# Moving the joint query and key projection of one attention forward, and taking out five idle products, in a two-layer transformer block on eight cores

**Profiler page.** The page is one execution under the profiler, slowest core; times in us unless marked ns, Lnnn a source line. Parts: engine busy times, 40 slices in busy tenths (PEclk is TensorE's granted clock), DMA queues, the critical chain, the costliest instruction groups (busy, mean ns, idle before and its releaser), DMA issues.

```text
span 277.7 us, 6304 instructions; the slowest of 8 cores (273.8 to 277.7 us)
## 1 busy us (share of the span) xinstructions
PE 258.2 (93%) x2387; PEld 217.2 (78%) x2387; DVE 188.6 (68%) x474; ACT 158.3 (57%) x309; POOL 62.2 (22%) x70
## 2 busy tenths in 40 slices
PE   5696989999999989899999999999999999999992
PEld 4475878988988889768887876778788777989992
DVE  2589988997877668698999954468887213164224
ACT  2230358463652664668337767994234999993440
POOL 6384153441543323341000001310000003001000
PEclk9889799999999999999999999999999999999997
DMA  4999797000000000056100000243300000000000
GB/s 98 226 274 269 177 292 235 1 4 1 0 2 2 0 2 0 2 167 175 40 2 19 2 19 2 78 117 99 90 4 20 21 2 2 2 0 20 2 0 19
DMA packets 15117, 17.28 MB, mean 62 GB/s; under 512 B 2080, under 2 KB 10672, under 8 KB 15088
## 3 DMA queue, kind: packets, MB, share of 16 engines
q1 hardware_dynamic: 14288, 16.50, 21.5%
q10 hardware_dynamic: 800, 0.39, 0.5%
HBM read 14.00 MB, written 2.36 MB: 59 GB/s over the span
## 4 chain that ended last, share of the span: by engine, by line
PE 76%; DVE 10%; ACT 4%; DMA 3%; issue 3%; POOL 2%; ACTq 1%; DVEq 0%; POOLq 0%
PE up_bank L1074 13%; PE down_bank L1093 10%; PE value_bank L1093 9%; PE score L1074 6%; PE value_bank L992 5%; PE score L925 5%; PE small L857 3%; PE score L1026 3%; DMA wv<-in_L_attn_Wv 3%; PE score L1040 3%; PE value_bank L985 2%; PE score L912 2%; DVE pm L1285 2%; PE small L849 2%; PE score L966 2%
## 5 line engine op out<-in xcount | busy, mean ns | idle before, releaser
L602 ACT ACTIVATE probs<-score 128x1024 f32<-128x1024 f32 x48 | 47.8, 1025 | 15.8 <-PE score L966 11.6
L1074 PE MATMUL up_bank<-hidT,w 128*128 128x256 f32 x176 | 46.9, 389 | 1.2 <-ACT half_up L577 0.8
L724 POOL TENSOR_TENSOR rstd<-ve,half 128x2 f32<-128x2 f32 x12 | 8.6, 720 | 147.5 <-DVE ve L1225 147.4
L577 ACT ACTIVATE half_up<-up_bank,half_b 128x256 f32<-128x256 f32 x64 | 27.0, 476 | 24.2 <-PE up_bank L1074 21.9
L1325 DVE TENSOR_REDUCE most<-score 128x4 f32<-128x1024 f32 x32 | 38.1, 1222 | 3.7 <-PE score L1026 2.3
L1074 PEld LDWEIGHTS up_bank<-hidT,w 128*128 128x128 f32 x176 | 30.2, 190 | 6.8 <-ACT half_up L577 2.2
L1093 PE MATMUL down_bank<-w,hT 128*128 128x128 f32 x256 | 32.9, 277 | 0.0
L1093 PE MATMUL value_bank<-w,hT 128*128 128x128 f32 x256 | 32.8, 277 | 0.0
L1093 PEld LDWEIGHTS down_bank<-w,hT 128*128 128x128 f32 x256 | 31.1, 192 | 1.5 <-issue 0.2
L1093 PEld LDWEIGHTS value_bank<-w,hT 128*128 128x128 f32 x256 | 30.9, 192 | 1.1
L1406 DVE SCALAR_TENSOR_TENSOR hT<-tanh_up,half_up 128x512 f32<-128x512 f32 x32 | 22.7, 715 | 3.8 <-ACT tanh_up L585 2.9
(11 more groups left out here) (173 smaller groups left out, 412.1 us busy)
## 6 DMA issues: line engine op xcount, KB each, us to landing
w<-in_L_ffn_w SPq DMA_DIRECT2D x2, 1024.0 KB, 11.1
w<-in_L_ffn_We SPq DMA_DIRECT2D x2, 1024.0 KB, 11.2
by_head<-halves SPq DMA_DIRECT2D x8, 256.0 KB, 2.6
ks<-by_head SPq DMA_DIRECT2D x12, 128.0 KB, 2.8
qs<-by_head SPq DMA_DIRECT2D x12, 128.0 KB, 2.9
qs<-mostT SPq DMA_DIRECT2D x4, 128.0 KB, 2.7
rows<-in_rows SPq DMA_DIRECT2D x1, 448.0 KB, 5.2
rows<-in_rows SPq DMA_DIRECT2D x1, 320.0 KB, 8.1
```

Source lines behind the costliest of these rows:

```text
L577: last = act.activation(half_up[:, i % 2, ft % 2, :], src, ACT.Identity, scale=0.5, bias=half_b1[:, at])
L602: act.activation(probs[:, x % KEPT, :], src[:, :], ACT.Exp, scale=SCALE).then_inc(probs_ready.sem, 1)
L1074: last = pe.matmul(hidden_bank(i)[:, (ft % 2) * L:(ft % 2 + 1) * L], w1[:, layer_of(f), e, ft * P:(ft + 1) * P], hidT[:, f % B, :], start= ...
```

**Starting point.**

| What | Value |
|---|---|
| median of 3 runs | 280.25 us (280.02 to 281.51) |
| profiled execution | 279.48 us, span 277.7 us on the slowest core (273.8 to 277.7) |
| TensorE busy | 258.2 us, 93% |
| VectorE busy | 188.6 us, 68% |
| ScalarE busy | 158.3 us, 57% |
| GpSimd busy | 62.2 us, 22% |
| chain that ended last | PE 76%, DVE 10%, ACT 4%, DMA 3%, issue 3% |
| exponentials (128x1024) | 48, mean 1025 ns |

**Reference program.**

```python
x = L0_attn_hidden_states                      # (16, 256, 128)
xn = layernorm(x)
x = x + L0_attn(xn) + L0_ffn(xn)               # relative attention; mixture of 8 experts, top 2
xn = layernorm(x)
x = x + L1_attn(xn) + L1_ffn(xn)               # attention; a block with its own attention and 8 experts, top 2

def L1_attn(x):                                # 16 heads of 8; L1_ffn's own attention is alike
    q, k, v = x @ Wq.T + bq, x @ Wk.T + bk, x @ Wv.T + bv
    probs = softmax(q * 8 ** -0.5 @ k.T)       # per head
    return (probs @ v) @ Wo.T + bo

def L1_ffn(x):
    out1 = layernorm(x + attention(x), g1, b1) # weights Wq, Wk, Wv, Wo without a bias on q, k, v
    gate, chosen = top2(softmax(out1 @ Wr))
    acc = sum(gate[e] * (gelu(out1 @ We1[e] + be1[e]) @ We2[e] + be2[e]) for e in chosen)
    return layernorm(out1 + acc, g2, b2)
```

**Modification.** The tensor list runs `qk.4` right behind `turn_x.3` (the transposition of the second sequence) and `turn_values.9`, instead of between `score.12` and `score.13`. `high.4` on ScalarE and `low.4` on VectorE move to match: `high.4` behind `take_x.3`, `low.4` between `norm_x.3` and `bias1.3`. `fill.5`, five idle products between `qk.5` and `most.16`, is taken out. Only the three lists change.

```diff
   # "tensor"
-        down.30 turn_most.3 down.31 score.4 score.5 turn_values.8 values.9 score.6 score.7 values.10 turn_x.3
-        turn_values.9 score.8 score.9 values.11 v.4 turn_values.10 fill.2 turn_values.11 values.12 turn_ao.2 score.10
-        score.11 turn_values.12 o.2 fill.1 score.12 qk.4 score.13 values.13 score.14 score.15 turn_hid.2 values.14
-        turn_values.13 logits.2 turn_values.14 up.32 v.5 values.15 fill.4 up.33 turn_values.15 qk.5 fill.5 most.16
+        down.30 turn_most.3 down.31 score.4 score.5 turn_values.8 values.9 score.6 score.7 values.10 turn_x.3 turn_values.9 qk.4 score.8 score.9 values.11 v.4 turn_values.10 fill.2 turn_values.11 values.12 turn_ao.2 score.10
+        score.11 turn_values.12 o.2 fill.1 score.12 score.13 values.13 score.14 score.15 turn_hid.2 values.14
+        turn_values.13 logits.2 turn_values.14 up.32 v.5 values.15 fill.4 up.33 turn_values.15 qk.5 most.16
   # "scalar"
-        exp.20 exp.21 take_values.9 exp.22 exp.23 take_values.10 take_x.3 exp.24 take_values.11 exp.25 take_v.4
-        take_values.12 take_ao.2 exp.26 exp.27 exp.28 high.4 exp.29 take_values.13 exp.30 take_hid.2 take_values.14
+        exp.20 exp.21 take_values.9 exp.22 exp.23 take_values.10 take_x.3 high.4 exp.24 take_values.11 exp.25 take_v.4
+        take_values.12 take_ao.2 exp.26 exp.27 exp.28 exp.29 take_values.13 exp.30 take_hid.2 take_values.14
   # "vector"
-        split_most.3 add.15 var_x.3 divide.8 norm_x.3 bias1.3 divide.9 divide.10 divide.11 divide.12 add_o.2 var_x1.2
-        norm_x1.2 low.4 divide.13 take_logits.2 divide.14 router.2 take_v.5 compare.2 divide.15 choose.2 take_most.16
+        split_most.3 add.15 var_x.3 divide.8 norm_x.3 low.4 bias1.3 divide.9 divide.10 divide.11 divide.12 add_o.2 var_x1.2
+        norm_x1.2 divide.13 take_logits.2 divide.14 router.2 take_v.5 compare.2 divide.15 choose.2 take_most.16
```

**Predicted.** Bound: mostly TensorE, with short waits for ScalarE and VectorE. VectorE's order, less 0.5 us back at the projection's old place, gives +2.4 us at the hand-over; some 0.6 from the idle products leaves +1.8: 282.0 us, range 280.0 to 283.6.

**Effect.** New time over old: 1.0109, so slower.

The changed kernel takes 282.65 us (median; before, measured beside it, 280.02 us). The ratio to the kernel before is 1.0109, with a 95% interval of 1.0072 to 1.0147: slower by about 3.0 us (1.09% of 280.02); the two medians alone differ by 2.63 us. Ratios and mean spans leave out the few slow runs: one of the nine of the kernel before took 312.83 us, and in one of 311.81 us timed beside the experiments the cores of one die had a mean clock of 0.82 to 0.87. The profiled execution took 282.97 us; the spans of its cores lie between 276.8 and 281.2 us, on the slowest core, core 5, 281.2 us.

The account below looks back on a forecast made before the run.

Parts of the forecast that it names:

- the direction and the mechanism: VectorE's group 9: low parts ahead of three additions and the division delay TensorE's next transposition of values 2.9 us; kernel slower.
- The rival that the forecast named: VectorE's delay lands on slack between groups; projection's 1.13 and idle products' 1.35 us return: 279.0 us; no separate chance given.
- what the old place gives back: Projection's old place, where it filled a wait for exponentials of 1.03 us each: 0.5 of its 1.13 us returns.
- the idle products are worth less than their length: Hand-over: the next expert product then waits for the GELU, shifted to 190.25, so only some 0.6 of 1.35 us returns.
- the earlier copies: Hand-over: they buy nothing, since the copies were already there when the idle products ended.
- the wait for the division: Group 9: division ends near 173.0, so TensorE's next transposition of values, at 170.09 before, starts some 2.9 us later.

**Why the time went up, and by more than the sum said.**

**The main cause.** The move put VectorE's low parts ahead of work that was ready, and TensorE waited for that work. With only VectorE's step put back behind the bias additions and a division, the kernel took 279.89 us and was slower than the original by 0.37% (0.07 to 0.66%) instead of 1.09%. The stretch from TensorE's transposition of the second sequence to its first expert product behind the hand-over (where the second sequence's attentions take over from the first's) took 21.58 us instead of 24.16 (original: 20.92). What follows the stretch, 89.2 us, did not change. The stretch adds up as follows, each difference between two kernels that differ in the step named alone:

| Step | Stretch, us | Difference |
|---|---|---|
| original | 20.92 | |
| idle products taken out | 20.36 | -0.56 |
| projection and high parts moved, low parts behind additions and division | 21.58 | +1.22 |
| low parts moved ahead of the additions, waits filled with idle products so that the clock holds | 23.19 | +1.61 |
| those fillings taken out again (the changed kernel, mean of 8 cores) | 24.16 | +0.97 |

VectorE's order, with the clock that fell behind it, is thus 2.58 us of the 3.80 that were lost against the 0.56 gained.

**Right: the direction and the mechanism.** The forecast was 282.0 us, slower; 282.65 us was measured, inside its range of 280.0 to 283.6. That the two times lie 0.65 us apart is in part luck: the loss itself was forecast as 1.8 us, and the traces have 3.24. The forecast said that VectorE, which works its list in order, would hold three bias additions of 0.43 us and a division back behind the moved low parts, that TensorE's next transposition of values waits for that division, and that everything behind shifts alike. The trace shows just this: VectorE idle for 3.54 us, then 0.69 us of low parts, three additions, the division, and TensorE waiting 1.36 us. The Trainium skill, page "TensorE: Matmul & The Clock Gate", section "Architectural detail: the array is 16× 32×32, not 1× 128×128", says of ScalarE and VectorE that they are strictly first in, first out. This trace agrees: the additions, which had started at 166.94 in the original, started at 171.59, behind the low parts (0.30 us of it because the whole stretch began later). The rival that the forecast named, in which the delay lands on slack and the kernel takes 279.0 us, did not come: the delay of 3.3 us at the transposition of values stood undiminished at the transposition of the attention's output on the core with an undisturbed clock. Its terms, the projection's 1.13 and the idle products' 1.35 us taken off 280.25 and 0.5 to 1 us of waiting added, would give 278.3 to 278.8 and not 279.0.

**Right: what the old place gives back.** The forecast counted 0.5 us for the projection's 1.13 us at its old place, because it had filled a wait for exponentials. In the changed kernel on the core with an undisturbed clock the delay shrinks from 3.33 us at the output's transposition to 2.83 us at the transposition ahead of the router: 0.50 us. With VectorE's step put back it shrinks from 1.72 to 1.22 us, again 0.50, and TensorE waits 0.40 us for an exponential there. The reason held; that the size met the measurement so closely is luck, as no row gave the 0.5.

**Right: the idle products are worth less than their length.** The forecast said that of their 1.35 us only some 0.6 come back, since the expert product then waits for the GELU. With only these products taken out of the original, the stretch got 0.56 us shorter, the kernel took 278.16 us, and on its slowest core the expert product waited 0.63 us for the GELU. The forecast that the earlier copies buy nothing held too: without the idle products the first scores did wait for copies (they started 18.95 to 19.71 us into the stretch), but the expert product started at the same 20.35 to 20.37 us everywhere.

**Short: the wait for the division.** The forecast put the shift of TensorE's transposition of values at 2.9 us, and it was 3.3 us. The pieces were right, the handovers between them were not counted in full: from the end of the low parts to the first addition 0.15 us, about 0.03 between VectorE's steps, and 0.26 from the division's end to TensorE's start. The last of these is most of the difference. At the hand-over this made +2.83 where +2.4 was forecast, and +2.27 at the expert product where +1.8 was, both at an undisturbed clock.

**Missed: the clock.** The forecast had no term for it. The changed order gave TensorE waits of 0.50, 0.17, 1.36 and 0.61 us within 6.2 us; the original had only the last of them there. On seven of eight cores the granted clock then fell, on one of them to 0.50 over a whole stretch of 3 us, and there 32 products of values took 1.79 us instead of 1.08; the eighth core kept 1.00 and was 0.94 to 1.28 us quicker over the stretch. With the waits filled by idle products all eight cores kept 1.00 and the stretch took 23.19 us everywhere. So the clock cost 0.97 us on the mean core, about a third of the loss of 3.24. The time of the slowest core did not show it: 282.74 us with the waits filled against 282.65. The span averaged over cores and runs was 277.67 us against 278.47, though the two were not timed side by side. The Trainium skill, page "TensorE: Matmul & The Clock Gate", section "Part 1: The HAM clock gate", says that the gate has a half and a full setting, and that how busy the engine has been sets which one applies. The 0.50 and the 1.00 of these rows agree with the two settings, and the filled waits with the rest; but one core that ran TensorE for 1.87 us of a stretch of 4.00 kept 1.00 behind it, where another with 2.04 lost it.

In sum: +1.8 forecast, +0.47 for the handovers with small remainders of the sum, and +0.97 for the clock make the +3.24 of the traces. By the ratio of 1.0109 the loss is 3.05 us, by the two medians 2.63.

**What the measurements leave open.** The 1.22 us that the move costs without VectorE's step were not taken apart by a run. The trace puts 0.50 us of it to TensorE's wait for the transposed tokens and about 0.2 to the projection of values, which started later behind the products ahead of it (1.19 us after their start instead of 1.01), it seems because VectorE's low parts still held the bank `small`. The rest is the part of the projection's time that its old place did not give back. Which property of the waits decides whether the clock falls was not tried; one core with the same waits kept it.

**What to carry to other kernels.**

When a step is moved forward on one engine, look at every list that it drags along: a step that waits, put ahead of steps that are ready, delays them by its wait and its own length, and with them whoever needs them next. Price a removed filler by what the engine meets next (here a GELU: 0.56 of 1.35 us), and an added series of waits on TensorE by the clock as well as by their length. Where the slowest of eight cores is timed, a stage measured core by core in the trace resolves differences that the time cannot.

**What the runs showed of the hardware.**

TensorE's granted clock fell although none of its waits ahead of the fall was longer than 1.36 us, and the fall differed between cores with the same program and the same waits: clock 1.00 and a stage of 23.19 us on one, 24.13 to 24.47 us on seven. Eight idle products of 128x128 put into three of these waits kept 1.00 on all eight cores, and with it the stage agreed within 0.02 us. Five idle products taken out ahead of a wait for the GELU of up to 0.89 us left the clock at 1.00 on all eight. (The stage runs from the second sequence's transposition to the first expert product behind the hand-over.)
